# A graph-network kernel: loads wait for fewer clears, node numbers are transposed on chip before their store, the parts' table is cleared at the end of pass 1

**Profile.** One profiled execution on the slowest core, in us unless ns is written; L12 is line 12 of the kernel. 1 busy time (PEld: TensorE's weight loads), 2 busy tenths in 40 slices (PEclk: granted clock), 3 DMA queues, 4 the chain that ended last, 5 costly groups with the idle time before them and its releaser, 6 DMA issues.

```text
span 10028.3 us, 208528 instructions
## 1 busy us (share of the span) xinstructions
PE 7740.5 (77%) x62918; PEld 6951.9 (69%) x62918; DVE 6910.1 (69%) x17234; ACT 3073.6 (31%) x3970; POOL 7185.3 (72%) x7644
## 2 busy tenths in 40 slices
PE   6777777757888888767777777688888878888887
PEld 5676676645666666666666666577777767777776
DVE  5777777756777777766666666777777767767767
ACT  2222222212111111131111111355555545555554
POOL 5777777754777777657777777577777767777775
PEclk7777777768999999978888888899999989999998
DMA  5333333312222222234444444211111111111111
GB/s 117 80 80 79 80 80 80 79 46 40 47 47 46 48 46 46 40 93 104 104 103 104 104 104 103 65 37 37 35 37 37 35 36 37 35 38 38 35 38 31
DMA packets 1227576, 619.22 MB, mean 62 GB/s; under 512 B 1067729, under 2 KB 1096355, under 8 KB 1226676
## 3 DMA queue, kind: packets, MB, share of 16 engines
q0 software_dynamic: 241248, 352.27, 16.2%
q1 hardware_dynamic: 985556, 257.15, 11.6%
HBM read 587.74 MB, written 24.85 MB: 61 GB/s over the span
## 4 chain that ended last, share of the span: by engine, by line
POOL 63%; issue 24%; PE 5%; DVE 4%; DMA 3%; ACT 1%; DVEq 0%; SPq 0%; ACTq 0%; POOLq 0%
POOL work L728 26%; POOL work L703 23%; POOL work L680 14%; PE psum L1068 1%; DMA work<-kv_table,src_idx 1%; PE psum L1388 1%; DVE big L1433 0%; ACT big L806 0%; PE psum L1089 0%; PE psum L1019 0%; PE psum L996 0%; DMA work<-x_table,src_idx 0%; DVE big L1487 0%; PE psum L1042 0%; DVE psum L1513 0%
## 5 line engine op out<-in xcount | busy, mean ns | idle before, releaser
L728 POOL DMA_INDIRECT work<-kv_table,src_idx x3224 | 3042.1, 944 | 1120.1 <-issue 1019.2
L1487 DVE TENSOR_TENSOR acc<-acc,psum 64x128 f32 (+1 forms) x4040 | 1135.7, 281 | 1065.1 <-PE psum L1068 833.5
L680 POOL DMA_INDIRECT work<-xt_table,src_idx x1487 | 1408.5, 947 | 491.2 <-issue 452.3
L1388 PE MATMUL psum<-big 128*128 128x192 bf16 x18918 | 1680.1, 251 | 1.1 <-issue 0.9
L1388 PEld LDWEIGHTS psum<-big 128*128 128x128 bf16 x18918 | 1594.0, 100 | 86.9 <-issue 80.0
L703 POOL DMA_INDIRECT work<-y_table,src_idx x1387 | 1319.9, 952 | 429.4 <-issue 420.3
L703 POOL DMA_INDIRECT work<-x_table,src_idx x1387 | 1314.1, 947 | 432.9 <-issue 419.0
L1068 PE MATMUL psum<-onehot,work 128*64 128x128 f32 x6464 | 924.2, 304 | 544.1 <-DMA work<-x_table,src_idx 191.4
L1469 DVE TENSOR_TENSOR onehot<-psum,dst_rel 128x1024 f32<-128x1024 f32 x1010 | 1224.2, 1212 | 116.9 <-issue 66.2
L1068 PEld LDWEIGHTS psum<-onehot,work 128*64 128x64 f32 x6464 | 815.7, 154 | 626.3 <-issue 419.5
L1487 DVE TENSOR_TENSOR big<-big,psum 64x128 f32 (+1 forms) x4040 | 1136.5, 281 | 28.4 <-DVE acc L1487 25.1
(11 more groups left out here) (254 smaller groups left out, 9699.7 us busy)
## 6 DMA issues: line engine op xcount, KB each, us to landing
work<-q_table SPq DMA_DIRECT2D x3232, 32.0 KB
work<-kv_table,src_idx POOLq DMA_INDIRECT x3224
edge_in<-in_edge_attr_dram SPq DMA_DIRECT2D x201, 256.0 KB
onehot_t<-code_line SPq DMA_DIRECT2D x50, 576.0 KB
edge_in<-in_edge_attr_dram SPq DMA_DIRECT2D x201, 128.0 KB
work<-xt_table,src_idx POOLq DMA_INDIRECT x1487
work<-x_table,src_idx POOLq DMA_INDIRECT x1387
work<-y_table,src_idx POOLq DMA_INDIRECT x1387
```

The source lines that it names most:

```text
L680: pool.indirect_dma_start(gin_rows[:, g % 4, k, :], None, xt_table, bass.IndirectOffsetOnAxis(src_idx[:, t:t + 1], 0)).then_inc(row_gather ...
L728: pool.indirect_dma_start(gathered_rows(u, width)[:, k, :], None, table, bass.IndirectOffsetOnAxis(src_idx[:, t:t + 1], 0)).then_inc(C["ga ...
L1388: mm = nc.tensor.matmul(dense_ps[:, q // 2, q % 2, :], slot(t, s)[:, q * P:(q + 1) * P], parts_of[:, t, :], start=False, stop=t == BLOCKS ...
L1487: nc.vector.tensor_tensor(to, to, of(k)[0:width, 0:P], ALU.add).then_inc(C["added"], 1)
```

**Timings so far.**

| what | us |
|---|---|
| time, median of three | 10043.68 |
| the profiled execution's own time | 10030.15 |
| its span | 10028.3 |
| busy: TensorE, VectorE, GpSimd, ScalarE | 7740.5, 6910.1, 7185.3, 3073.6 |
| GpSimd's first gather of pass 1 starts at | 92.57 |
| third gathers of pass 1 start at (GpSimd idle 13.47 before) | 125.96 |
| part_line's first store on the sync queue starts at, takes | 29.87, 9.40 |
| the read back of part_sums starts at | 2258.72 |

**Computes.**

```python
def layer0(x, Wq, Wk, Wv, Wo, src, dst):           # 4 heads of 16
    q, k, v = x @ Wq, x @ Wk, x @ Wv               # [6250, 64] each
    scores = einsum('ehd,ehd->eh', q[dst], k[src]) / 4
    alpha = scatter_softmax(scores, dst)           # softmax over the edges of one destination
    agg = segment_sum(alpha[:, :, None] * v[src], dst)
    return agg @ Wo
edge_index = stack([src, dst])
x = layernorm(x + layer0(x, ...))
x = layernorm(x + layer1(x, edge_attr_32, ..., edge_index))
x = layernorm(x + layer2(x, edge_attr_64, ..., edge_index))
x = layernorm(x + layer3(x, ..., edge_index))      # two sums over src with a dense layer behind each
```

**Patch.** The clear of the whole of nodes becomes a clear of its last four tiles, and the loads wait for the clears of the edge lists and of that tail alone; the weight loads and the first lines of part_line wait for all the clears. The node numbers of parts (two values for each tile) and of the tiles' starts, which lay down the partitions, are turned by three transposes on TensorE and copied by ScalarE, so that their stores write whole lines. The clear of part_sums is issued behind the last window load of pass 1 and takes its zeros from edge_in, which this layer does not use otherwise (its first 68 columns are cleared by the statement that cleared them before in another tile); the scatter waits for it.

```diff
@@ -257,12 +257,14 @@
         nat_cuts = onehot[:].rearrange("p u k e -> p (u k e)")[:, 0:NAT * CUT].rearrange("p (c e) -> p c e", e=CUT)
         small = onehot_t[:].rearrange("p u k e -> p (u k e)")
         start_f = small[:, 0:NAT]
-        start_i = small[:, NAT:2 * NAT].bitcast(i32)
         at = 2 * NAT
         part_nodes = small[:, at:at + 2 * NAT].rearrange("p (c w) -> p c w", w=2)
         minus = small[0:1, at + 2 * NAT:at + 2 * NAT + P]
         nat_parts = small[0:PART_TILES, at + 2 * NAT + P:at + 2 * NAT + 3 * P].rearrange("p (a e) -> p a e", a=2)
-        nothing = small[:, at + 2 * NAT + 3 * P:at + 2 * NAT + 3 * P + A]
+        nothing = edge_in[:].rearrange("p u k f -> p (u k f)")[:, 0:A]
+        line_rows = small[0:NAT, 4 * P:6 * P].rearrange("c (p w) -> c p w", w=2)
+        start_rows = small[0:NAT, 6 * P:7 * P].bitcast(i32)
+        assert at + 2 * NAT + 3 * P <= 4 * P
 
 
         coded = big[:, 0:2 * GROUP * (P + 2)].rearrange("p (u k j) -> p u k j", u=2, k=GROUP)
@@ -447,7 +449,7 @@
         GRAPH_IN = 16 * 6
         assert NFULL % CHUNK == 0
         NODES_IN = 16 * (NFULL // CHUNK + 1 + len(first_loads))
-        LINES_OUT = 16 * 5
+        LINES_OUT = 16 * 4
         STORED = 16 * CHUNKS
 
         def table_of(K, i):
@@ -1781,13 +1783,12 @@
                 sp.dma_start(nodes[:, tiles(i), :], x[bass.ds(i * CP, CP), :].rearrange("(t p) d -> p t d", p=P)
                              ).then_inc(nodes_in, 16)
             sp.dma_start(nodes[0:NREM, NFULL, :], x[NFULL * P:N, :]).then_inc(nodes_in, 16)
-            sp.dma_start(part_sums.rearrange("(t p) f -> p t f", p=P), nothing.unsqueeze(1).to_broadcast([P, NODE_TILES, A])
-                         ).then_inc(lines_out, 16)
+            sp.wait_ge(filled, 2)
             sp.dma_start(part_line[0:1, 0:P], minus).then_inc(lines_out, 16)
             sp.dma_start(part_line[0:1, P + 2 * NAT * P:2 * P + 2 * NAT * P], minus).then_inc(lines_out, 16)
-            sp.wait_ge(graph_cast, 4)
-            sp.dma_start(part_line[0, P:P + 2 * NAT * P].rearrange("(c p w) -> p c w", p=P, w=2), part_nodes).then_inc(lines_out, 16)
-            sp.dma_start(start_line.rearrange("c p -> p c"), start_i, allow_slow_non_contiguous=True).then_inc(lines_out, 16)
+            sp.wait_ge(graph_out, 1)
+            sp.dma_start(part_line[0, P:P + 2 * NAT * P].rearrange("(c p w) -> c p w", p=P, w=2), line_rows).then_inc(lines_out, 16)
+            sp.dma_start(start_line[:], start_rows).then_inc(lines_out, 16)
             store_tables(sp, K0, 2)
             sp.wait_ge(lines_out, LINES_OUT)
             sp.dma_start(starts[:], start_line.rearrange("c p -> (c p)").rearrange("(a n) -> a n", a=1)).then_inc(starts_in, 16)
@@ -1807,6 +1808,8 @@
             wait_tables(sp, K0)
             sp.dma_start(part_line_in, part_line[0:1, P - 1:P + PARTS + 1].to_broadcast([P, PARTS + 2])).then_inc(parts_in, 16)
             load_windows(sp, A0, score_regs, None)
+            sp.dma_start(part_sums.rearrange("(t p) f -> p t f", p=P), nothing.unsqueeze(1).to_broadcast([P, NODE_TILES, A])
+                         ).then_inc(lines_out, 16)
             sp.wait_ge(parts_out, 16 * PART_TILES)
             sp.dma_start(node_parts, part_sums.rearrange("(t p) f -> p t f", p=P)).then_inc(parts_back, 16)
             store_tables(sp, K1, 1)
@@ -1840,15 +1843,16 @@
             pool.wait_ge(consts, 3)
             nc.gpsimd.affine_select(out=ident[:], in_=ident[:], compare_op=ALU.not_equal, fill=1.0, base=0,
                                     pattern=[[-1, P]], channel_multiplier=1).then_inc(consts, 1)
-            pool.wait_ge(filled, 1)
+            pool.wait_ge(filled, 2)
             for to, v in weight_loads:
                 pool.dma_start(to, v).then_inc(weights_in, 16)
             pool.wait_ge(graph_ps, 1)
             pool.wait_ge(graph_cast, 7)
             clear_sums()
-            pool.wait_ge(graph_out, 2)
+            pool.wait_ge(graph_out, 3)
             wait_tables(pool, K0)
             gather(pool, A0, kv_table, 2 * D, [(A0["product"], 1), (A0["kept"], 1)])
+            pool.wait_ge(lines_out, LINES_OUT + 16)
             for c in range(PART_TILES):
                 pool.wait_ge(parts_act, 3 + c // 4)
                 pool.indirect_dma_start(part_sums, bass.IndirectOffsetOnAxis(part_index[:, c:c + 1], 0), part_rows[:, c, :], None,
@@ -1871,6 +1875,9 @@
         @block.scalar
         def _(act):
             act.wait_ge(graph_ps, 1)
+            for w in range(2):
+                nc.scalar.copy(line_rows[:, :, w], banks(3)[0:NAT, (1 + w) * P:(2 + w) * P])
+            nc.scalar.copy(start_rows, banks(3)[0:NAT, 3 * P:4 * P]).then_inc(graph_out, 1)
             for b in range(2):
                 n = min(NATW - b * 1024, 1024)
                 last = nc.scalar.copy(dst_rel[:, b * 1024:b * 1024 + n],
@@ -1911,11 +1918,14 @@
             pe.wait_ge(graph_cast, 3)
             for c in range(NAT):
                 nc.tensor.transpose(bank[c // 8][:, c // 4 % 2, c % 4 * P:(c % 4 + 1) * P], flt_rel[:, c, :], ident[:])
-                last = nc.tensor.transpose(bank[2 + c // 8][:, c // 4 % 2, c % 4 * P:(c % 4 + 1) * P], flt_src[:, c, :], ident[:])
-            last.then_inc(graph_ps, 1)
-            pe.wait_ge(graph_out, 1)
+                nc.tensor.transpose(bank[2 + c // 8][:, c // 4 % 2, c % 4 * P:(c % 4 + 1) * P], flt_src[:, c, :], ident[:])
+            pe.wait_ge(graph_cast, 4)
+            for w in range(2):
+                nc.tensor.transpose(banks(3)[0:NAT, (1 + w) * P:(2 + w) * P], part_nodes[:, :, w], ident[:])
+            nc.tensor.transpose(banks(3)[0:NAT, 3 * P:4 * P], start_f, ident[:]).then_inc(graph_ps, 1)
+            pe.wait_ge(graph_out, 2)
             keep_busy(banks(3), 3)
-            pe.wait_ge(graph_out, 2)
+            pe.wait_ge(graph_out, 3)
             pe.wait_ge(weights_t, 1)
             pe.wait_ge(nodes_in, NODES_IN)
             project(pe, K0, w_qkv)
@@ -1955,7 +1965,7 @@
             regs = [dve.alloc_register(f"dve_start{k}") for k in range(GROUP)]
             nc.vector.memset(nat_src, 0)
             nc.vector.memset(nat_dst, 4 * NPAD)
-            nc.vector.memset(nodes[:], 0.0)
+            nc.vector.memset(nodes[:, NFULL:, :], 0.0).then_inc(filled, 1)
             nc.vector.memset(minus, -1.0)
             nc.vector.memset(w_1e[:], 0.0)
             nc.vector.memset(w_2e[:], 0.0)
@@ -1967,9 +1977,9 @@
             nc.vector.memset(nat_cuts, 0.0).then_inc(filled, 1)
             dve.wait_ge(graph_in, GRAPH_IN)
             link(nc.vector.tensor_copy(flt_dst, nat_dst))
-            link(nc.vector.tensor_scalar_min(start_f, flt_dst[:, :, 0], float(N - 1)))
-            nc.vector.tensor_copy(start_i, start_f).then_inc(graph_cast, 1)
+            nc.vector.tensor_scalar_min(start_f, flt_dst[:, :, 0], float(N - 1)).then_inc(graph_cast, 1)
             nc.vector.tensor_copy(flt_src, nat_src).then_inc(graph_cast, 1)
+            dve.wait_ge(graph_cast, 1)
             nc.vector.tensor_tensor(flt_rel, flt_dst, start_f.unsqueeze(2).to_broadcast([P, NAT, P]),
                                     ALU.subtract).then_inc(graph_cast, 1)
             nc.vector.tensor_copy(part_nodes, flt_dst[:, :, 0:P:P - 1]).then_inc(graph_cast, 1)
@@ -2000,7 +2010,7 @@
                 link(nc.vector.tensor_tensor(b_2e[:], b_2e[:], b_part[:], ALU.subtract))
                 last = nc.vector.tensor_copy(b_parts[at:at + 1], b_2e[at:at + 1].unsqueeze(1).to_broadcast([1, GROUP, D]))
             last.then_inc(w_scaled, 1)
-            dve.wait_ge(graph_out, 2)
+            dve.wait_ge(graph_out, 3)
             dve.wait_ge(consts, 4)
 
             nc.vector.tensor_copy(head_rows[:, 0:D].rearrange("h (a d) -> h a d", d=DH),
```

**Effect.** The kernel needs nearly the same time, 0.18% less.

The changed kernel took 10021.61 us (median of 19 runs, 10007.48 to 10035.15) against 10042.03 us for the kernel before (19 runs, 10032.18 to 10051.63). The ratio is 0.9982 with a 95% interval of 0.9975 to 0.9988: 20.4 us, or 0.18%, faster.

A forecast was written before the change was run, and what follows sets the result against it. GpSimd's gathers were taken to set the pace, starting only once the tables are stored; 18 us (third chunk copy) plus 8 (faster chunks) gave 26 us off, so 10018 us, 8 times in 10 between 10005 and 10035.

The forecast's parts named there:

- Loads start 5.6 us earlier: Ahead of pass 1: loads awaiting three clears, nodes' clear cut to its tail, start near 5.2 us instead of 10.85.
- Transposes and copies of the node numbers give back 1.8 us: Ahead of the projection: three more transposes and small copies cost some 1.8 us, so it starts about 3.8 us earlier.
- Third copy 18 us earlier: Projection before pass 1: ScalarE's 15.22 us wait goes nearly whole, moving its third chunk copy from 56.58 to about 38.6.
- TensorE stays fast once the stall is gone, worth 8 us: Projection after the third copy: 2.1 to 2.4 us a chunk, ten chunks in 23 us instead of 31.
- If the clock falls to half all the same, only about 14 us remain.: Projection before pass 1: fallback case where TensorE still drops to half clock, leaving about 14 us of gain.
- The clear at the end of pass 1 is off the path, as GpSimd idles 80 us there: End of pass 1: the moved clear, at most 27 us, costs nothing because GpSimd idles 80.3 us before the scatter.

**Why the prediction was right, and where it was not.**

The forecast was 10018 us, between 10005 and 10035, from a gain of 26 us: 18 at ScalarE's third copy of a projected chunk and 8 from there to the last store of the tables. Measured were 10021.61 us and a gain of 20.4. The time is in the range and near its middle. The likeliest outcome, faster by over 0.2%, did not come: the gain is 0.18% (0.12 to 0.25%). The main term was right, 19.4 us for 18. Two other steps missed by 4 to 5 us each, both towards too much gain. That the time lies nearer to the forecast than the gain does is luck: the kernel before measured 1.65 us less beside the change than the 10043.68 from which the forecast set out.

- **Main cause.** The gain is the stall of the projection ahead of pass 1 that went away, and it did so because the 1.7 MB clear and the stores of node numbers in pieces of 4 and 8 bytes no longer stand ahead of the tables' first stores on the sync queue. ScalarE's third chunk copy waited 15.22 us for a table store before and 0.49 after. With the earlier loads alone, the clear and the pieces left in place, 16.02 us of that wait remained, and pass 1's first gather came 6.5 us earlier. With the clear moved as well, or the pieces turned into whole lines as well, the wait fell to 4.7 us, and the gather came 17.7 to 17.9 us earlier; with both, 23.2. A 0.5 KB store behind the clear took 9.40 us to issue before, and 0.35 us without the clear. The first q store, behind clear and pieces, took 11.9 us from issue to landing before and 2.5 after. The Trainium skill, in "DMA: Bandwidth & Descriptors", section "Queues, rings and completion order", says that each transfer engine takes the work of one queue in the order of its ring. The trace before agrees: the tables' very first store, issued at 42.70 behind the clear and the pieces, took 12.8 us to land. With the pieces alone ahead, the first q store was issued freely and still took 6.8 us to land, after the transfer engines had stood idle for 2 us (0 GB/s from 30 to 32 us); how the pieces did that stays open.
- **Loads start 5.6 us earlier.** They start 6.2 us earlier (10.85 to 4.63). Right.
- **Transposes and copies of the node numbers give back 1.8 us.** They cost about 0.9 us themselves: the filler matmuls behind them, which only keep TensorE busy, began at 26.14 us, against 25.20 and 25.25 in the two kernels with early loads and without the transposes. A further 1.7 us, which the forecast did not have, went to the clock: these fillers ran at a granted clock of 0.66 (25 to 30 us) and took 4.54 us instead of 2.84. With the clear put back at the head they followed the same pause of 2.15 us and yet ran at 1.00 (they also began earlier there, at 25.10, as the edge lists' transposes went from 0.42 to 0.27 us each at 21 us instead of 23); with the clear held behind the last gather they were slow again. Why was not found. The two lines, of the change and of the kernel with the clear at the head:

```profile
26.14 4.54 PE L1009 MATMUL psum<-dst_rel,ident 128*128 128x512 f32 x6 [2.15 <-ACT dst_rel L1883]
25.10 2.84 PE L1009 MATMUL psum<-dst_rel,ident 128*128 128x512 f32 x6 [2.15 <-ACT dst_rel L1882]
```

- **Third copy 18 us earlier.** Right: 19.4, of which 14.7 are the shorter wait and 4.7 the earlier first copy (37.99 to 33.34).
- **TensorE stays fast once the stall is gone, worth 8 us: the step that failed.** TensorE projected seven chunks at its full clock (2.4 GHz, 1.56 us for eight matmuls) instead of four, and while it did, the copies followed each other every 2.1 us in the mean (33.34 to 46.15), as forecast. But the clock fell to half (1.2 GHz, 2.92 us) from 46 us on all the same, after 1.33 us of idle time. From the third copy to the last store it took 28.87 us, against 32.67 before, so 3.8 us were gained where 8 were forecast. In the kernels where the clear or the pieces were put back, a stall of 4.7 us still lay ahead of the third copy, the matmuls were slow from 40 us on, and this stretch took 32.67 us, exactly as before. Taking away the second blocker brought 5.3 to 5.5 us at the first gather: 3.8 of them are this stretch. The wait ahead of it shrank by 4.2 to 4.3 us, but the first copy came 2.6 to 2.7 us later, behind the late and slow fillers.
- **"If the clock falls to half all the same, only about 14 us remain."** The forecast's own terms leave 18 there, not 14. The two kernels with one blocker put back, slow in the whole stretch, gained 17.7 and 17.9 us at the first gather.
- **The clear at the end of pass 1 is off the path, as GpSimd idles 80 us there: wrong by 5 us.** GpSimd does sit idle before the scatter, but only because it waits for the chain that begins at the last gather. The clear was issued 0.5 us ahead of that gather, and VectorE read it 10.6 us after its issue; with the clear at the head it was 3.8 to 4.5 us. The scatter's lead over before shrank from 22.6 us at the last gather to 17.7. Held back until the gather had landed, the clear let it land within 3.1 us and brought 3 of these 5 us back at the scatter; the other 2 are open. The slack had been read at the waiting engine instead of at the chain that it waits for. By the Trainium skill, in the same section, a transfer engine takes turns between the queues that have work for it, so two transfers share it. The trace agrees: the gather on GpSimd's queue landed 10.5 us after its issue beside the clear on the sync engine's, and within 3.1 us without it.

So 19.4 + 3.8 - 4.9 = 18.3 us is what the traces account for up to the scatter (17.7 measured there, the rest was lost within pass 1), against a measured 20.4 with an interval of about 12 to 25 us.

**What to carry to other kernels.**

A clear or a scattered store that nobody needs yet is not free if it stands ahead of a store that others wait for on the same queue: look at what the queue's next transfer had to wait for, and look for a second blocker beside the first (here removing either of two took away 11.3 of 16.0 us of stall). Where an engine's long idle time is offered as slack, follow the chain that it waits for back to where it starts, and see whether the moved transfer lands there. When single executions spread by 20 us, read a change of 20 us at fixed points in the program and time it over many runs.

**What the runs showed of the hardware.**

TensorE's granted clock fell to half while it was at work, with a pause of 1.33 us just ahead. The windows view of the kernel after, before and behind the fall (columns as above):

```profile
31.00:40.00 9.00, 8.38 (x47) 6.70 (x46) 2.43 (x2) 6.80 (x19) 6.42 (x2) 1.00 0.42 118
40.00:46.00 6.00, 4.85 (x27) 3.60 (x25) 0.00 (x0) 3.40 (x10) 4.82 (x1) 1.00 0.56 153
46.00:66.00 20.00, 18.55 (x56) 14.98 (x56) 0.00 (x0) 9.27 (x25) 0.00 (x0) 0.53 0.50 138
```

It was busy 13.2 of the 15 us before the fall and 18.55 of the 20 us after it, and the clock did not come back within them. With the clear of part_sums put back at the head it was busy for all of these 20 us at a granted clock of 0.50. And in a later stage with the same instructions (from the scatter at the end of pass 1 to the first gather of pass 2) the granted clock of six executions, one of each kernel, lay between 0.54 and 1.00 over 30 us, and the stage took 150 to 166 us; the three at 0.94 and more took 150 to 154, the three at 0.67 and less 162 to 166. These 16 us go with the clock and with no part of the change, and they are most of what the change is worth.
